# A mask folded into keys and values, and a router with its loads and casts in another order

**Trace summary.** The page is one execution under the profiler, slowest core; times in us unless marked ns, Lnnn a source line. Parts: engine busy times, 40 slices in busy tenths (PEclk is TensorE's granted clock), DMA queues, the critical chain, the costliest instruction groups (busy, mean ns, idle before and its releaser), DMA issues.

```text
span 732.3 us, 15736 instructions
## 1 busy us (share of the span) xinstructions
PE 597.2 (82%) x5619; PEld 525.8 (72%) x5619; DVE 526.8 (72%) x1098; ACT 350.5 (48%) x872; POOL 264.9 (36%) x279
## 2 busy tenths in 40 slices
PE   6569999899246899999965999997923999999950
PEld 4269899799133788888854999986622899999940
DVE  7577988488986799999862888886568445554537
ACT  3636776432144544444433676654430555555520
POOL 3667777500200000000010667777002355555420
PEclk9579999999755999999986999999865999999995
DMA  8100000210000000000005000000570122222229
GB/s 233 61 5 2 3 2 3 66 55 1 0 0 0 1 1 1 2 1 1 1 0 172 3 2 3 2 2 2 191 270 18 56 80 79 75 81 74 73 74 307
DMA packets 27589, 36.67 MB, mean 50 GB/s; under 512 B 4014, under 2 KB 22255, under 8 KB 27388
## 3 DMA queue, kind: packets, MB, share of 16 engines
q1 hardware_dynamic: 23772, 25.46, 10.8%
q0 software_dynamic: 3744, 10.23, 4.5%
HBM read 26.37 MB, written 9.31 MB: 49 GB/s over the span
## 4 chain that ended last, share of the span: by engine, by line
PE 36%; DVE 21%; issue 4%; DMA 3%; SPq 2%; ACT 2%; POOL 0%; POOLq 0%; DVEq 0%; ACTq 0%
PE ps L1387 9%; PE ps L1388 8%; PE ps L1389 8%; PE ps L1500 3%; PE ps L1790 2%; PE ps L1485 2%; DVE fhs L687 2%; DVE fh L745 2%; DVE x_sb L923 2%; DVE fha L696 1%; DVE fh L697 1%; DMA el_w<-in_L_ffn_W_dram 1%; PE ps L1469 1%; DVE fha L695 1%; PE ps L1767 1%
## 5 line engine op out<-in xcount | busy, mean ns | idle before, releaser
L953 POOL TENSOR_TENSOR rstd<-mv,eps_col 128x4 f32<-128x4 f32 (+3 forms) x9 | 1.8, 205 | 257.8 <-DVE mv L480 257.8
L990 POOL TENSOR_TENSOR p_lo<-prob,p_hi 128x616 f16<-128x616 f32 x64 | 87.1, 1361 | 4.0
L984 POOL CAST p_hi<-prob 128x616 f16<-128x616 f32 x64 | 44.5, 696 | 52.4 <-ACT prob L1135 52.2
L1143 ACT ACTIVATE pT<-ps 128x512 f32<-128x512 f32 (+1 forms) x96 | 46.9, 523 | 29.7 <-PE ps L1485 29.2
L469 DVE CAST ehT_hi<-ehid 128x512 fp32r<-128x512 f32 x39 | 16.7, 427 | 61.2 <-ACT ehid L1364 61.2
L1050 POOL DMA_INDIRECT y_rows<-rn,dst_row x39 | 38.7, 991 | 57.3 <-DVE rn L904 57.3
L1046 POOL DMA_INDIRECT rn<-x_rows,src_row x39 | 38.6, 989 | 57.1 <-DVE dst_row L871 45.5
L1135 ACT ACTIVATE prob<-prob 128x616 f32<-128x616 f32 x64 | 45.9, 717 | 26.9 <-DVE prob L577 26.9
L577 DVE TENSOR_TENSOR prob<-ps,smax 128x308 f32<-128x308 f32 x128 | 55.3, 473 | 2.2
L572 DVE TENSOR_REDUCE smax<-ps 128x8 f32<-128x616 f32 x64 | 50.5, 789 | 1.1 <-PE ps L1469 0.8
L1350 ACT ACTIVATE eh<-ps 128x512 f32<-128x512 f32 x39 | 23.3, 597 | 56.0 <-PE ps L1389 56.0
(11 more groups left out here) (288 smaller groups left out, 2023.9 us busy)
## 6 DMA issues: line engine op xcount, KB each, us to landing
el_w<-in_L_ffn_W_dram SPq DMA_DIRECT2D x16, 512.0 KB, 8.1
eh_w<-y_rows SPq DMA_DIRECT2D x16, 256.0 KB, 5.9
x_sb<-in_x_dram SPq DMA_DIRECT2D x4, 512.0 KB, 7.8
x_rows<-rn SPq DMA_DIRECT2D x4, 512.0 KB, 9.7
out_dram<-x_sb SPq DMA_DIRECT2D x16, 128.0 KB, 3.7
stage<-in_L_xattn_W_dram SPq DMA_DIRECT2D x2, 512.0 KB, 3.7
eb<-in_L_ffn_b_dram SPq DMA_DIRECT2D x1, 1024.0 KB, 9.5
w<-in_L_ffn_w_down_dram SPq DMA_DIRECT2D x1, 704.0 KB, 7.7
```

Source lines behind the costliest of these rows:

```text
L984: pool.tensor_copy(p_hi[:, t % 2, c], prob[:, t % 2, c]).then_inc(s["hi"], 1)
L990: pool.tensor_tensor(p_lo[:, t % 2, c], prob[:, t % 2, c], p_hi[:, t % 2, c], ALU.subtract).then_inc(s["lo"], 1)
L1143: act.activation(dst, ps[:, 4 + g % 2, 0:(c[g + 1] - c[g]) * P // 2], ACT.Copy).then_inc(s["pev"], 1)
```

**Starting point.**

| what | value |
|---|---|
| time, median of 3 | 735.27 us |
| the profiled execution's time, and its span | 734.02 us, 732.3 us |
| busy: PE, DVE, ACT, POOL | 597.2, 526.8, 350.5, 264.9 us |
| matmul instructions | 5619 |
| chain that ended last, by engine | PE 36%, DVE 21%, issue 4%, DMA 3% |
| mean granted TensorE clock | 0.897 |

**Task.**

```python
x = x + tanh(g_xattn[0]) * L0_xattn(layernorm(x), ctx)          # no mask
x = x + tanh(g_ffn[0]) * L0_ffn(layernorm(x))                   # 4-bit quantised
x = x + tanh(g_xattn[1]) * L1_xattn(layernorm(x), ctx, mask)
x = x + tanh(g_ffn[1]) * L1_ffn(layernorm(x))                   # 8 experts, top 2

def L1_xattn(x, context, context_mask, Wq, Wk, Wv, Wo):          # 16 heads of 16
    scores = einsum('bhid,bhjd->bhij', x @ Wq, context @ Wk) * scale
    scores = where(context_mask, scores, max_neg)
    return (softmax(scores) @ (context @ Wv)) @ Wo

def L1_ffn(x, gate, W1, b1, W2, b2):
    raw_gate = softmax(x @ gate)
    gate_topk = raw_gate where among the top 2, divided by their sum
    expert_out = relu(x @ W1[e] + b1[e]) @ W2[e] + b2[e]
    return sum over e of gate_topk[e] * expert_out[e]
```

**Modification.** In the first stage the mask is loaded to all partitions. Second-attention keys that the mask drops become the mean of the kept keys of that batch, and their values and their entries in the summing column become 0, with a case for a batch that keeps none. The mask row and its matmuls in the scores go away. In the router all loads of experts 3 to 7 are issued before the rows are stored; GpSimd instead of ScalarE casts experts 3 to 5; the low part of expert 7 is made after the weights of the picks; 7 filler matmuls (keep_warm) instead of 10 stand ahead of the router, and the one in each tile of it is gone. Declarations are left out here, and the reordering of counts; `beyond_vbd` is a tile of 372 float32 that nothing uses.

```diff
@@ -382,6 +393,8 @@
         def _(sp):
             xt = I["x"].rearrange("b (t p) d -> p (b t) d", p=P)
             sp.dma_start(ctxT[:, :, :], I["ctxT"].rearrange("(k p) m -> p k m", p=CP)).then_inc(ld["ctx"], 16)
+            sp.dma_start(mask_u8[:, :], I["mask"].rearrange("b m -> (b m)").rearrange("(a n) -> a n", a=1).broadcast_to([P, B * M]))\
+                .then_inc(ld["ctx"], 16)
             for n in range(2):
                 sp.dma_start(wk[:, n], I[f"L{n}_xattn_Wk"].rearrange("(k p) n -> p k n", p=CP)).then_inc(ld["k"], 16)
             sp.dma_start(bk_col[:, :], I["L0_xattn_bk_cols"]).then_inc(ld["k"], 16)
@@ -400,7 +413,6 @@
                 sp.dma_start(x_sb[:, 4 * c:4 * c + 4], xt[:, 4 * c:4 * c + 4]).then_inc(ld["x1" if c else "x0"], 16)
             sp.dma_start(gates[:, 0:2], I["g_xattn"].rearrange("(a n) -> a n", a=1).broadcast_to([P, 2])).then_inc(ld["bias"], 16)
             sp.dma_start(gates[:, 2:4], I["g_ffn"].rearrange("(a n) -> a n", a=1).broadcast_to([P, 2])).then_inc(ld["bias"], 16)
-            sp.dma_start(mask_u8[:, :], I["mask"].rearrange("b m -> (b m)").rearrange("(a n) -> a n", a=1)).then_inc(ld["bias"], 16)
             barrier(sp, 1)
 
             sp.dma_start(stage1[:, 0].rearrange("p (k n) -> p k n", k=KD), I["L0_xattn_W1"].rearrange("(k p) n -> p k n", p=P)).then_inc(ld["w1"], 16)
@@ -433,16 +445,13 @@
             sp.dma_start(rank[:, :], I["c_rank"]).then_inc(ld["rank"], 16)
             sp.dma_start(eb1[:, :, :], I["L1_ffn_b1_cols"].rearrange("p (e f) -> p e f", f=FH)).then_inc(ld["eb"], 16)
 
-            load_expert(3)
-            load_expert(4)
-            load_expert(5)
+            for e in range(EARLY_E, EXPERTS):
+                load_expert(e)
             xr = x_rows.rearrange("(t p) d -> p t d", p=P)
             for c in range(4):
                 sp.wait_ge(rt["xn"], 4 * c + 4)
                 sp.dma_start(xr[:, 4 * c:4 * c + 4], rn[:, 4 * c:4 * c + 4]).then_inc(rows_out, 16)
             sp.dma_start(eb2[:, :, :], I["L1_ffn_b2"].rearrange("(a e) n -> a e n", a=1).broadcast_to([P, EXPERTS, D])).then_inc(ld["eb"], 16)
-            for e in range(6, EXPERTS):
-                load_expert(e)
 
             for n in range(YRING):
                 sp.wait_ge(y_out[n], 16 * len(range(n, SLOTS, YRING)))
@@ -484,16 +493,26 @@
             ch.done(dve.memset(ones_f[:, :], 1.0))
             ch.done(dve.memset(eps_col[:, 0:TILES], EPS))
             ch.done(dve.memset(eps_col[:, TILES:], -0.5))
-            ch.done(dve.memset(mask_row[:, :, :], 0.0))
-            ch.link(dve.memset(one_row[:, :], 0.0))
-            ch.link(dve.memset(one_row[0:1, :], 1.0))
-            assert ch.n == 6
+            assert ch.n == DVE_CONSTANTS
+            dve.wait_ge(ld["ctx"], 32)
+            flat = lambda a: a[:, :, :].rearrange("p b m -> p (b m)")
+            ch.link(dve.tensor_copy(flat(keep), mask_u8[:, :]))
+            ch.link(dve.tensor_reduce(kept[:, :], keep[:, :, :], AX.X, ALU.add))
+            ch.done(dve.tensor_scalar(flat(leave), flat(keep), -1.0, 1.0, ALU.mult, ALU.add))
+            ch.link(dve.tensor_scalar(per_kept[:, :], kept[:, :], 1.0, None, ALU.max))
+            ch.done(dve.reciprocal(per_kept[:, :], per_kept[:, :]))
+            ch.done(dve.tensor_scalar(none_kept[:, :], kept[:, :], 0.5, None, ALU.is_lt))
             dve.wait_ge(ld["const"], 48)
+            ch.link(dve.tensor_tensor(keep_on_rows[:, :, :], keep[0:M], bcast(ident[0:M, 0:M], 1, B), ALU.mult))
+            ch.link(dve.tensor_reduce(v_keep[:, :], keep_on_rows[:, :, :], AX.X, ALU.add))
+            ch.link(dve.tensor_tensor(v_keep[:, :], v_keep[:, :], none_kept[0:M], ALU.max))
+            ch.done(dve.tensor_copy(v_keep_b[:, :], v_keep[:, :]))
+            assert ch.n == VALUES_KEPT
             dve.wait_ge(kp["zero"], 1)
             for j in range(PT):
 
-                dst = vbd[:, :, :, j, 0, :].rearrange("p a b (s c) -> p (a b) s c", c=SLOT)[:, :, :, HD]
-                ch.done(dve.tensor_copy(dst, bcast(head_mask[:, j, :], 1, 2 * B)))
+                dst = vbd[:, 0, :, j, 0, :].rearrange("p b (s c) -> p b s c", c=SLOT)[:, :, :, HD]
+                ch.done(dve.tensor_copy(dst, bcast(head_mask[:, j, :], 1, B)))
             for n in range(2):
                 for hf in range(2):
                     dve.wait_ge(kp["k_ready"], 2 * n + hf + 1)
@@ -502,17 +521,23 @@
                         dve.wait_ge(ld["k"], 48)
                         ins = dve.tensor_scalar(kT[:, n, hf], src, bk_col[:, hf:hf + 1], HD ** -0.5, ALU.add, ALU.mult)
                     else:
-                        ins = dve.tensor_scalar(kT[:, n, hf], src, HD ** -0.5, None, ALU.mult)
+                        ins = dve.scalar_tensor_tensor(out=kT[:, n, hf], in0=src, scalar=HD ** -0.5, in1=flat(keep), op0=ALU.mult, op1=ALU.mult)
                     ins.then_inc(kp["k_used"], 1)
+                    if n == 1:
+                        continue
                     dve.wait_ge(kp["k_used"], 2 * n + hf + 1)
-                    ins = split(kT_hi[:, n, hf], kT_lo[:, n, hf], kT[:, n, hf])
-                    if n == 1:
-                        ins.then_inc(kp["kT_ready"], 1)
-                        continue
-                    ch.link(ins)
+                    ch.link(split(kT_hi[:, n, hf], kT_lo[:, n, hf], kT[:, n, hf]))
                     for b in range(B):
                         for hi in (True, False):
                             ch.done(spread_keys(dve, n, hf, b, hi))
+            dve.wait_ge(kp["k_used"], 4)
+            by_batch = kT[:, 1].rearrange("p h (b m) -> p h b m", b=B)
+            ch.link(dve.tensor_reduce(k_mean[:, :, :], by_batch, AX.X, ALU.add))
+            ch.link(dve.tensor_tensor(k_mean[:, :, :], k_mean[:, :, :], bcast(per_kept[:, :], 1, 2), ALU.mult))
+            ch.link(dve.tensor_tensor(k_fill[:, :, :, :], bcast(k_mean[:, :, :], 3, M), bcast(leave[:, :, :], 1, 2), ALU.mult))
+            ch.link(dve.tensor_tensor(by_batch, by_batch, k_fill[:, :, :, :], ALU.add))
+            both_parts = lambda a: a[:, 1].rearrange("p h n -> p (h n)")
+            split(both_parts(kT_hi), both_parts(kT_lo), both_parts(kT)).then_inc(kp["kT_ready"], 1)
             dve.wait_ge(ld["x0"], 16)
             for t in range(SOON):
                 moments(t)
@@ -520,10 +545,16 @@
             hi, lo, at = splits[0]
             dve.wait_ge(act_done, 1)
             ch.done(dve.tensor_tensor(lo, stage[:, at], two_parts(hi), ALU.subtract))
+            dve.wait_ge(kp["b_ready"], 1)
+            for j in range(PT):
+                r = ROWS[j]
+                dst = vbd[0:r, 1, :, j, 0, :].rearrange("p b (s c) -> p b s c", c=SLOT)[:, :, :, HD]
+                on_rows = ps[0:r, 0, j * B:(j + 1) * B]
+                ch.done(dve.tensor_tensor(dst, bcast(on_rows, 2, NH_MAX), bcast(head_mask[0:r, j, :], 1, B), ALU.mult))
             for g in range(B):
                 for j in range(PT):
                     at = g * PT + j
-                    dve.wait_ge(kp["b_ready"], at + 1)
+                    dve.wait_ge(kp["b_ready"], at + 2)
                     nh = NHEAD[j]
                     src = ps[0:ROWS[j], 4 + at % 2, 0:3 * nh * HD].rearrange("p (c s d) -> p c s d", c=3, s=nh)
                     hm = bcast(bcast(head_mask[0:ROWS[j], j, 0:nh], 1, 3), 3, HD)
@@ -536,12 +567,6 @@
                         ins = dve.tensor_tensor(dst, src, hm, ALU.mult)
                     ins.then_inc(kp["b_used"], 1)
 
-            dve.wait_ge(ld["bias"], 48)
-            ch.link(dve.tensor_copy(mask_f[:, :], mask_u8[:, :]))
-            for b in range(B):
-                src = bcast(mask_f[:, b * M:(b + 1) * M], 1, HPB)
-                dst = mask_row[0:1, b].rearrange("p (h m) -> p h m", m=M)
-                ch.link(dve.tensor_scalar(dst, src, -1.0, BIG, ALU.add, ALU.mult))
             barrier(dve, 1)
 
 
@@ -799,7 +824,7 @@
                 dve.wait_ge(mo["hi"], EARLY_E * PIECES + e - EARLY_E + 1)
                 dve.tensor_tensor(el_w[:, e], two_parts(el_w[:, e]), two_parts(eh_w[:, e]), ALU.subtract).then_inc(mo["weights"], 1)
 
-            for e in range(EARLY_E, EARLY_E + len(HIGH_AT)):
+            for e in range(EARLY_E, EARLY_E + POOL_E):
                 weights_low(e)
             dve.wait_ge(rt["logit"], TILES)
             dve.wait_ge(ld["rank"], 16)
@@ -859,7 +884,6 @@
             ch.link(dve.tensor_reduce(at_tile[:, :], over[:, :, :], AX.X, ALU.add))
             dve.tensor_scalar(meta[:, :], at_tile[:, :], EXPERTS - 1.0, None, ALU.min).then_inc(rt["meta"], 1)
 
-            weights_low(7)
             dve.wait_ge(rt["picked"], 1)
             row_of, pick_of = ps[:, 5, 0:SLOTS], ps[:, 5, SLOTS:2 * SLOTS]
             ch.done(dve.tensor_scalar(pick_id[:, :], pick_of, float(P), -float(P), ALU.mult, ALU.add))
@@ -883,6 +907,8 @@
             ch.link(dve.reciprocal(ls[3][:, :], ls[2][:, :]))
             ch.link(dve.tensor_scalar(ls[3][:, :], ls[3][:, :], tanh_g[:, 3:4], None, ALU.mult))
```

(65 more changed lines are left out.)

**Effect.** The edit saved 1.3% of the run time.

The kernel after takes 724.19 us (median of 4 runs, 723.66 to 728.29), the one before 734.66 us in the same comparison (4 runs). The ratio is 0.9869, 95% interval 0.9836 to 0.9902: 1.3% faster. The profiled executions span 732.3 and 722.9 us, 9.4 us apart.

A forecast was written before the change was run, and what follows sets the result against it. TensorE was taken to pace the second attention, with VectorE soon its limit, and expert 6's load to hold VectorE in the router. Sum: 735.3 - 7 (attention) + 3 (first stage) - 7 (router) = 724 us, range 717 to 732.

The forecast's parts named there:

- 64 matmuls 0.14 us apart free 9 us, VectorE takes part of it: Second attention: TensorE sets the pace; removing mask-row matmuls frees 9 us, VectorE, about 85% busy, soon limits; 7 us counted.
- keys for GpSimd come 3.5 us later, its queue ends the stage: First stage: new VectorE mask work delays GpSimd's keys about 3.5 us; mask row's tail saves about 1.5; 3 us lost.
- 4.6 us from expert 6's load: Router: expert 6's load lands near 534, not 542.1, so VectorE goes on near 541.7, 4.6 us sooner.
- 2.2 us from moving the low part of expert 7: Router: putting expert 7's low part (2.3 us) behind the row numbers gives 2.2 us more.
- half a us for the shorter start: Router: the shorter start gives half a us, on top of 6.5 us taken for the router.
- GpSimd's three casts still end near 533 and VectorE goes on as before: Router: with loads moved, GpSimd's three casts still end near 533; VectorE then goes on near 541.7, 4.6 us sooner.
- a clock at its lower level without the filler matmuls: Router and first expert slots: clock stays at half, attention gain eaten, first stage loses 5 us; near 739; no separate chance.

The follow-up runs named there:

- the mask's part alone: Kernel after with the router's edits undone (loads, casts on ScalarE, low part of expert 7 early, filler matmuls as before): 729.27 us, ratio 0.9932.
- the router's part alone: Kernel before with all loads ahead of the rows, three casts on GpSimd, low part of expert 7 late, fewer filler matmuls: 730.09 us, ratio 0.995.

**Why the prediction was right, and where its terms were off.**

It forecast 724 us (717 to 732), from 7 us won in the second attention, 3 us lost in the first stage and 7 us won in the router. Measured: 724.19 us against 734.66, ratio 0.9869. Every ratio here is against the kernel before.

**The main cause.** Two things left the path: matmuls in the second attention and a wait for a load in the router. Each was tried by itself. In the second attention TensorE sets the pace, and 64 matmuls left it: with only those removed the kernel took 725.34 us (ratio 0.9896) and that stage 119.6 us instead of 126.4. In the router VectorE stood idle for the load of expert 6: with the loads of experts 6 and 7 put back behind the rows, the changed kernel took 728.16 us instead of 724.4, and VectorE waited 3.99 us again. The same order of loads, put alone into the kernel before, took the wait away in both its traces (6.5 us from the logits' copy to the tile counts instead of 11.2), but timed 0.0% faster in one comparison and 0.6% in the other, so of this half the mechanism is firmer than the size. A smaller gain in the router, 1.9 us, is the later low part of expert 7: with it added to the order of loads, the time from the first row to the first copy of an expert's hidden rows fell from 48.5 to 46.7 us. Given back were 2.5 us in the first stage.

**Second attention: 7 us forecast, 7.2 measured.** The step "64 matmuls 0.14 us apart free 9 us, VectorE takes part of it" held, though its reason only half did. VectorE became busier (82% to 88% of the steady stretch) and did not become the limit; TensorE stayed busy for 83.9 of 85 us. In the steady part the first reductions of scores of successive tiles are 6.55 and 6.84 us apart in turn, and 5.98 and 6.45 us in the changed kernel: 0.48 less on average, where four matmuls are 0.56. So most of the spacing is won there, and most of what is missing from the 9 us is missing at the stage's two ends (the last two tiles win 0.4 us each). No single wait was found for it. That the forecast took 2 us off for VectorE and came out near is in part luck: VectorE was not what took them.

**First stage: 3 us lost, 2.5 in the trace.** The step "keys for GpSimd come 3.5 us later, its queue ends the stage" is what the trace shows: 3.24 us later, and the next stage starts 0.1 us behind GpSimd's last operation instead of behind the mask row. By times, the mask's part alone (ratio 0.9932) against only the matmuls out (0.9896) gives 2.6 us, with intervals that overlap. The 2.5 us is against the shorter of two first stages that kernels without the mask's part show: 31.2 to 31.4 us in three profiles, 34.4 to 34.7 in three others with the same code there. The four profiles with the mask's part lie between, at 33.7 to 34.2.

**Router: 7 us forecast, 6.0 measured; one step failed.** The terms "4.6 us from expert 6's load" and "2.2 us from moving the low part of expert 7" measured 4.8 and 1.9. The term "half a us for the shorter start" (7 filler matmuls instead of 10) is not seen by itself: the router's first row comes 126.4 us after the second attention's start in the kernel before and with the router's part alone, and 119.5 us after it with the mask's part alone against 119.2 with both. The failed step is "GpSimd's three casts still end near 533 and VectorE goes on as before": the casts do end in time, 14.5 us after the first row, but the logits' copy comes 1.1 us later than before. A GpSimd cast and a VectorE low part exclude each other. In the kernel after:

```profile
523.43 3.17 POOL L1071 CAST eh_w<-el_w 128x2048 fp32r<-128x2048 f32 x1 [0.91 <-DMA el_w<-in_L_ffn_W_dram]
...
526.55 1.89 POOL L1071 CAST eh_w<-el_w 128x2048 fp32r<-128x2048 f32 x1
```

```profile
522.56 2.29 DVE L825 TENSOR_TENSOR el_w<-el_w,eh_w 128x2048 fp32r<-128x2048 f32 x1 [3.38 <-POOL eh_w L1071]
...
526.63 3.95 DVE L825 TENSOR_TENSOR el_w<-el_w,eh_w 128x2048 fp32r<-128x2048 f32 x1 [1.78 <-POOL eh_w L1071]
```

The cast of 3.17 us starts inside a low part that ends at 524.85; 524.85 + 1.89 = 526.74, about its end. The low part of 3.95 us starts 0.08 us after a cast that ends at 528.44; 528.44 + 2.29 = 530.73, about its end (530.58). Within 0.15 us, each second operation ends as if it had waited for the end of the first. The Trainium skill has this in "SBUF — State Buffer", section "Who interferes with whom": a VectorE instruction with two SBUF inputs contends with a GpSimd instruction that reads SBUF, and the ports that the two share are an exclusive lock. The trace agrees, with 3.17 us instead of 1.89 and 3.95 instead of 2.29. With loads and late low part alone, casts on ScalarE and all filler matmuls, the stretch from the first row to the logits' copy was 17.6 us against 20.1 with the whole router part on the kernel before, and the kernel took 728.57 us (ratio 0.9917) against 730.09 (0.995), two ratios whose intervals overlap.

**The rival: a clock at its lower level without the filler matmuls.** The prediction priced it as a way to end near 739. It is half true and hidden. In the changed kernel the granted clock is 0.67 and then 0.50 from 9 us after the first row, although TensorE counts as busy without a break up to there, and the last twelve logit matmuls take 2.57 us instead of 1.50, but they end at 526.8 and VectorE's low parts only at 532.8. Behind the logits the lower level is no news: the kernel before is at 0.50 from 540 to 560 us too, with all its filler matmuls, and experts and output take 164.1 us against 164.2. With the casts moved back to ScalarE it shows: the logits' copy waits 1.42 us for TensorE and the move gains nothing (724.38 us, ratio 0.9873). So the two edits hang together: the casts on GpSimd cost VectorE time, and with them on ScalarE the missing filler matmuls cost as much. The changed kernel with the casts on ScalarE and all filler matmuls was not run. An estimate from the two ratios that make it up, the mask's part alone (0.9932) and loads with the late low part (0.9917), is 0.985, some 1.4 us faster than the change; that is within the intervals.

**Not forecast: 2.2 us more in the dense layer and the quantised feed-forward.** No instruction of theirs changed. In the changed kernel's trace the six filler matmuls ahead of the dense layer take 2.74 us (1.47 before), the granted clock is 0.50 from 142 to 144 us, and the layer loses 1.6 us. The kernel with the mask's part alone has the same work up to there and reaches that point at the same time, and took 1.47 us and 46.7 us for the layer (46.8 before). So the change does not cost this in every execution. Whether it makes it more frequent is open: of the four profiles with the mask's part two show 2.74 us (the changed kernel, and the same with the loads put back), of the six without it none does. The other 0.6 us were not followed up.

**What to carry to other kernels.**

Where engines take their work strictly in order, look for a long operation with a late input that stands ahead of short ones whose inputs are ready: here one load's place in the queue held the whole ranking for 4.1 us. An extra matmul is worth at most its spacing (0.14 us; over the stage 0.11 us each came out) and not its modelled length (0.305 us), and only while TensorE sets the pace. Before work is moved to an idle GpSimd, ask what VectorE does in the same microseconds; and before filler matmuls are dropped, ask which engine ends that stretch once the next thing is moved.

**What the runs showed of the hardware.**

- A GpSimd cast of 128x2048 and a VectorE two-input operation of 128x2048 that overlap run one after the other: 3.17 and 3.95 us instead of 1.89 and 2.29.
- The same instructions ran at different speeds from one execution to the next. Ahead of the dense layer six matmuls took 2.74 us in two traces, where the granted clock fell to 0.50, and 1.47 in the others, one of which reached them 0.04 us later. In the first stage the granted clock does not show it: behind 11 us groups of four equal matmuls took 1.91 to 1.99 us in three traces and 1.03 to 1.09 in the others, all at a granted clock of 1.00. In that stage, which five of these kernels share, the first normalised rows came at 31.2 to 31.4 us in three profiles and at 34.4 to 34.7 in three others, two of those of one and the same kernel. The first attention, also the same in all of them, took 107.3 to 109.9 us.
- So one profile can be 3 to 4 us off another of the same kernel (728.0 and 731.8 us of span), and a change of 0.6% was measured once as 0.0% and once as 0.6%. Stage times within the traces were steadier: 6.5 us from the logits' copy to the tile counts in all six profiles that had the loads first.
- With one filler matmul in each tile of the router the granted clock stayed at 1.00 to the end of the logits (last twelve matmuls 1.50 to 1.51 us, six traces); without it, it fell to 0.50 (2.57 us, four traces), in three of them while TensorE still counted as busy without a break.
